# Iteration 0 of a pipelined attention and gate kernel: order of the first loads, of the last rows' processing, of the low value weights and of the scores

### What does this kernel compute?

```python
h = rms_norm(layernorm(x), norm_weight)
q, k, v = split(h @ w_qkv.T)
q, k = apply_rope(q), apply_rope(k)
k, v = concat(pm, k), concat(pm, v)
attn = softmax(where(causal, q @ k.T * scale, lowest))
x = x + (attn @ v) @ w_out.T
# second part, on y = layernorm(x), batch after batch
c = sigmoid(y_t @ wf.T + c @ uf.T + bf) * c + sigmoid(y_t @ wi.T + c @ ui.T + bi) * tanh(y_t @ wc.T + c @ uc.T + bc)
x = x + tanh(y @ wo.T + c_final @ uo.T + bo)
```

### What was edited?

The load of x_end is issued after the loads of cos and sin and no longer ahead of batch 0. Its statistics run in step 0 of iteration 0, its factors in a GpSimd chain of their own, its normalising in step 1, its transpose and its cast in step 2, its low part in step 5 as before. w_low(0) is placed ahead of the first normalise. The low part of the value weights is written in two halves in steps 1 and 2 and no longer in one piece in step 5 (semaphore counts follow). On TensorE, in iteration 0, the scores of steps 6 and 7 come ahead of the values, and project of step 7 comes ahead of the transpose of the maxima.

```diff
@@ -270,13 +270,13 @@
-            sp.dma_start(x_end[:, :], x_last).then_inc(S["ld_end"], 16)
             load_x(0)
             const_f32(sin[:, :], "sin").then_inc(S["ld_rope"], 16)
+            sp.dma_start(x_end[:, :], x_last).then_inc(S["ld_end"], 16)
             sp.dma_start(c_raw, consts_cast).then_inc(S["ld_c"], 16)
@@ -390,8 +390,20 @@
+            def factors_end():
+
+                one = slice(QT, QT + 1)
+                u = sh_u[:, one]
+                pool.wait_ge(S["end_stats"], 1)
+                G.tensor_tensor(u, sh_mv[:, one, 1], one_e2[:, one], ALU.mult).then_inc(S["pool_e"], 1)
+                pool.wait_ge(S["pool_e"], 1)
+                G.tensor_tensor(u, u, e1_e2[:, one], ALU.add).then_inc(S["pool_e"], 1)
+                pool.wait_ge(S["pool_e"], 2)
+                G.tensor_tensor(sh_r[:, one], u, expo[:, one], ALU.pow).then_inc(S["end_rstd"], 1)
+
             pool.wait_ge(S["casts_pool"], 14)
-            factors(QT + 1, 1, 0)
+            factors(QT, 1, 0)
+            factors_end()
@@ -479,8 +491,6 @@
             h_high(0, 0)
-            act.wait_ge(S["end_tr"], 1)
-            A.activation(h_end[:, 0, :], ps_sum[:, 0:P], ACT.Copy, scale=nw[:, :]).then_inc(S["end_hi"], 1)
             act.wait_ge(S["ld_wv"], 16)
@@ -514,6 +524,11 @@
                 cast(A.copy(ident_h[:, :], const("ident")))
+
+            def end_high():
+
+                act.wait_ge(S["end_tr"], 1)
+                A.activation(h_end[:, 0, :], ps_sum[:, 0:P], ACT.Copy, scale=nw[:, :]).then_inc(S["end_hi"], 1)
@@ -691,6 +706,8 @@
                         state_high(j - 3)
+                    if j == 0 and s == 2:
+                        end_high()
                     if j == 0 and s == 4:
@@ -745,12 +762,10 @@
             V.memset(ps_st[:, :, 0:SCOL], LOW_FILL).then_inc(S["filled"], 1)
-            dve.wait_ge(S["ld_end"], 16)
-            V.bn_stats(sh[:, QT, :], x_end[:, :])
             dve.wait_ge(ld_x[0], 16)
             link(V.bn_stats(sh[:, 1, :], x_sb[:, 0, D:2 * D]))
-            moments(sh, sh_mv, QT + 1).then_inc(S["h_stats"], 1)
+            moments(sh, sh_mv, QT).then_inc(S["h_stats"], 1)
@@ -759,23 +774,34 @@
+            w_low(0)
             dve.wait_ge(S["h_rstd"], 1)
             last.then_inc(S["h_xn"], 1)
-            normalise(QT, x_end[:, :]).then_inc(S["end_xn"], 1)
-            w_low(0)
             h_low(0, 0)
+            def end_stats():
+                dve.wait_ge(S["ld_end"], 16)
+                link(V.bn_stats(sh[:, QT, :], x_end[:, :]))
+                V.bn_aggr(sh_mv[:, QT, :], sh[:, QT, :]).then_inc(S["end_stats"], 1)
+
+            def end_norm():
+                dve.wait_ge(S["end_rstd"], 1)
+                normalise(QT, x_end[:, :]).then_inc(S["end_xn"], 1)
+
             def end_low():
                                        ALU.mult, ALU.subtract).then_inc(S["end_done"], 1)
+
+            def w_low_v(half):
                 dve.wait_ge(S["casts_act"], 5)
-                V.scalar_tensor_tensor(w_lo[:, 2 * DI:3 * DI], w_raw[:, 2 * DI:3 * DI], WS, w_hi[:, 2 * DI:3 * DI],
+                at = slice(2 * DI + half * 512, 2 * DI + half * 512 + 512)
+                V.scalar_tensor_tensor(w_lo[:, at], w_raw[:, at], WS, w_hi[:, at],
                                        ALU.mult, ALU.subtract).then_inc(S["casts_dve"], 1)
@@ -932,6 +958,13 @@
                         maxima(j, s - 3)
+                    if j == 0 and s == 0:
+                        end_stats()
+                    if j == 0 and s == 1:
+                        end_norm()
+                        w_low_v(0)
+                    if j == 0 and s == 2:
+                        w_low_v(1)
                     if j == 0 and s == 5:
@@ -1002,8 +1035,6 @@
             transpose_x(0)
-            pe.wait_ge(S["end_xn"], 1)
-            T.transpose(ps_sum[:, 0:P], xn0[:, QT * D:(QT + 1) * D], ident_f[:, :]).then_inc(S["end_tr"], 1)
             SPLIT = [(0, 0), (0, 1), (1, 0)]
@@ -1040,7 +1071,7 @@
                 if bj == 0 and m == 0:
-                    pe.wait_ge(S["casts_dve"], 4)
+                    pe.wait_ge(S["casts_dve"], 5)
                 if bj == 0 and m == 2:
@@ -1288,10 +1319,12 @@
                         transpose_top(j - 1, 1)
-                    if s == 7 and a:
+                    if s == 7 and a and j > 0:
                         transpose_top(j, 0)
                         project(j, p, s)
+                    if s == 7 and j == 0:
+                        transpose_top(j, 0)
                     if s == 0 and d and j - 3 == NB - 1:
@@ -1335,13 +1368,18 @@
                         out_bias(cf_bank, True)
+                    if j == 0 and s == 2:
+                        pe.wait_ge(S["end_xn"], 1)
+                        T.transpose(ps_sum[:, 0:P], xn0[:, QT * D:(QT + 1) * D], ident_f[:, :]).then_inc(S["end_tr"], 1)
+                    if j == 0 and s in (6, 7):
+                        scores_for_max(j, s - 3)
                     if s == 6 and a:
                         scores_for_max(j - 1, s + 5)
-                    if s >= 3 and a:
+                    if s >= 3 and a and (j > 0 or s < 6):
                         scores_for_max(j, s - 3)
@@ -1357,7 +1395,7 @@
                 if isinstance(j, int) and j == 2:
-                    pe.wait_ge(S["casts_dve"], 6)
+                    pe.wait_ge(S["casts_dve"], 7)
```

More of the change, by code:

```diff
@@ L169, in build @@
             "sp_tick pe_tick ld_x0 ld_x1 ld_b0 ld_b1 ld_b2 ld_b3 ld_w ld_wv ld_c ld_ident ld_rope ld_ffn ld_small ld_wo v_pm0 v_pm1 ld_end "
-            "filled casts_act casts_dve casts_pool end_xn end_tr end_hi end_done ve_ready ve_copied ve_stored "
+            "filled end_stats end_rstd pool_e casts_act casts_dve casts_pool end_xn end_tr end_hi end_done ve_ready ve_copied ve_stored "
             "h_stats h_rstd h_xn h_tr h_hi_done h_lo_done "
```

### Where does the old version spend its time?

One profiled execution on the slowest core, in us unless ns is written; L12 is line 12 of the kernel. 1 busy time (PEld: TensorE's weight loads), 2 busy tenths in 40 slices (PEclk: granted clock), 3 DMA queues, 4 the chain that ended last, 5 costly groups with the idle time before them and its releaser, 6 DMA issues.

```text
span 1131.2 us, 47261 instructions
## 1 busy us (share of the span) xinstructions
PE 1080.3 (95%) x18443; PEld 813.6 (72%) x18443; DVE 930.0 (82%) x3305; ACT 698.4 (62%) x1575; POOL 634.8 (56%) x816
## 2 busy tenths in 40 slices
PE   3879999999999999999999999999999999999996
PEld 2457777777777776777777777677777777777784
DVE  5778888888888888888888888788888888888745
ACT  3556666666666666666666666666665666666644
POOL 3545665576565647656555665555565565556420
PEclk8889999999999999999999999999999999999999
DMA  6213343332333442233333233333323333332215
GB/s 204 95 62 112 111 115 114 115 95 89 111 111 114 115 114 90 90 111 115 115 115 115 83 100 115 107 114 115 115 78 98 114 115 111 108 112 92 68 36 150
DMA packets 78031, 120.52 MB, mean 107 GB/s; under 512 B 13041, under 2 KB 35954, under 8 KB 77682
## 3 DMA queue, kind: packets, MB, share of 16 engines
q1 hardware_dynamic: 68714, 111.20, 32.5%
q10 hardware_dynamic: 9096, 6.30, 2.1%
HBM read 41.56 MB, written 8.78 MB: 45 GB/s over the span
## 4 chain that ended last, share of the span: by engine, by line
PE 59%; DVE 16%; DMA 14%; SPq 4%; issue 3%; POOL 2%; ACT 1%; DVEq 0%; POOLq 0%
PE bank_pv L1142 11%; PE bank L1034 11%; DMA rope_c<-rope_b 10%; PE bank_st L1098 8%; PE bank_sum L1179 5%; PE bank_sum L1163 4%; DVE masked L809 4%; PE bank_sm L1073 4%; PE bank L1056 3%; DMA linv_scratch<-linv 3%; SPq L312 3%; DVE linv L832 2%; DVE rope_a L798 2%; PE bank L1281 2%; PE bank L1283 2%
## 5 line engine op out<-in xcount | busy, mean ns | idle before, releaser
L407 POOL TENSOR_TENSOR qk<-rope_a,rope_c 128x512 f32<-128x512 f32 x256 | 341.0, 1332 | 312.9 <-DMA rope_c<-rope_b 288.9
L809 DVE CUSTOM_DVE_ANT_0 masked<-bank_sm,mask_q 128x132 bf16<-128x132 f32 (+1 forms) x1024 | 307.1, 355 | 17.7 <-PE bank_sm L1073 17.2
L798 DVE TENSOR_TENSOR rope_a<-bank,cos 128x512 f32<-128x512 f32 x256 | 174.1, 680 | 130.1 <-PE bank L1034 83.7
L400 POOL TENSOR_TENSOR prob<-prob 128x264 f32<-128x264 f32 x256 | 210.8, 823 | 117.1 <-ACT prob L544 108.3
L529 ACT ACTIVATE qk_h<-qk 128x512 f16<-128x512 f32 x256 | 160.4, 627 | 172.2 <-POOL qk L407 171.7
L544 ACT ACTIVATE prob<-bank_st 128x784 f32<-128x784 f32 x256 | 209.3, 817 | 59.7 <-PE bank_st L1107 58.9
L1142 PE MATMUL bank_pv<-prob,v_sb 128*64 128x256 f32 (+1 forms) x2048 | 224.8, 340 | 0.6 <-DVE raw L825 0.6
L1098 PE MATMUL bank_st<-qk 64*64 64x256 f32 (+3 forms) x4096 | 186.3, 299 | 0.4 <-issue 0.2
L1098 PEld LDWEIGHTS bank_st<-qk 64*64 64x64 f32 x4096 | 167.7, 134 | 9.6 <-issue 1.3
L799 DVE TENSOR_TENSOR rope_b<-bank,sin 128x512 f32<-128x512 f32 x256 | 173.8, 679 | 0.0
L1142 PEld LDWEIGHTS bank_pv<-prob,v_sb 128*64 128x64 f32 x2048 | 124.3, 136 | 54.4 <-issue 0.9
(11 more groups left out here) (237 smaller groups left out, 1732.1 us busy)
## 6 DMA issues: line engine op xcount, KB each, us to landing
rope_c<-rope_b SPq DMA_DIRECT2D x512, 128.0 KB, 2.3
rinv<-linv_scratch SPq DMA_DIRECT2D x124, 256.0 KB, 4.8
out<-x_sb SPq DMA_DIRECT2D x16, 256.0 KB, 3.7
linv_scratch<-linv SPq DMA_DIRECT2D x62, 64.0 KB, 2.1
x_sb<-x ACTq DMA_DIRECT2D x28, 128.0 KB, 5.5
xt<-w_qkv_t ACTq DMA_DIRECT2D x1, 1024.0 KB, 5.3
v_end<-v_end_scratch SPq DMA_DIRECT2D x64, 8.0 KB
v_sb<-pm_v SPq DMA_DIRECT2D x63, 8.0 KB
```

Source lines behind the costliest of these rows:

```text
L400: G.tensor_tensor(prob_2[:, s % 4, :, :], prob[:, s % 4, :, 0:NT - Q1], prob[:, s % 4, :, C0 + Q1:SCOL], ALU.add).then_inc(S["prob_added"], 1)
L407: G.tensor_tensor(qk[:, s, :].rearrange("p (u n) -> p u n", u=2)[:, :, 0:NT], rope_a[:, (NPAIR * j + s) % 3, :].rearrange("p (u n) -> p u ...
L798: V.tensor_tensor(rope_a[:, (NPAIR * j + s) % 3, :], proj_bank(j, s)[:, :], cos[:, :], ALU.mult)
L809: ins = V.tensor_tensor_reduce(masked[:, e, c0:c0 + n], ps_sm[:, e, c0:c0 + n], mask_q[:, c0:c0 + n], 1.0, LOWEST, ALU.add, ALU.max, top[: ...
```

### How fast was the old version?

| quantity | value |
|---|---|
| median of 3 runs | 1133.06 us |
| the profiled execution: its time, its span | 1133.03 us, 1131.2 us |
| TensorE matmul busy over the span | 1080.3 us, 95% |
| VectorE busy over the span | 930.0 us, 82% |
| TensorE busy, granted clock, 16 to 28 us | 7.34 of 12 us, 0.72 |
| TensorE busy, granted clock, 28 to 39 us | 6.98 of 11 us, 0.53 |
| TensorE busy, granted clock, 39 to 60 us | 19.98 of 21 us, 1.00 |
| TensorE busy, granted clock, 110 to 1100 us | 978.37 of 990 us, 1.00 |
| GpSimd rotation sum (L407), mean of 256 | 1332 ns |
| GpSimd chain of the norm factors in the prologue, start to end | 8.94 to 10.77 us |
| first project of batch 0 / of batch 1 starts on TensorE | 13.30 us / 38.35 us |
| VectorE idle before the rotations of steps 2 and 3 of iteration 0 | 0.98 us, 0.54 us |

### Did it help?

Change in run time: -0.37%.

| quantity | before | after |
|---|---|---|
| median | 1132.66 us (12 runs) | 1128.12 us (12 runs, 1123.58 to 1132.14) |
| ratio, with 95% interval | | 0.9963 [0.9948, 0.9979] |
| the profiled execution's span | 1131.2 us | 1125.4 us |

The kernel became 0.37% faster; with the ratio, 0.0037 x 1132.66 = 4.2 us (0.0021 to 0.0052 give 2.4 to 5.9 us). Single runs of one kernel lie 4 to 9 us apart, so the interval of a median can't resolve one microsecond. The trace shows more: TensorE carries out the same work in both kernels, and the start of the same matmul can be compared. The table gives the start of the first matmul of some projects (the first product of a pair of heads), read from the two timelines.

A forecast was written before the change was run, and what follows sets the result against it. TensorE, busy 978.37 of 990 us, bounds the steady stretch; only the first 40 us, paced by chains of waits, can move. 1.3 - 0.6 + 2.1 = 2.8 us (0.25%) gives 1130.2 us, range 1127.6 to 1132.8 us.

The forecast's parts named there:

- the three places named: Batch 0's start (+1.3 us), steps 0 to 2 (0.6 us lost) and steps 5 to 7 (+2.1 us).
- The most likely class: Whole kernel: time within 0.3% of the kernel before, chance 0.59.
- faster by over 0.3%: Whole kernel: time more than 0.3% below the kernel before, chance 0.36.
- The start: Batch 0's load, issued ahead of x_end's: at least 0.46 us gained, perhaps 1.44; counted as 1.3 us.
- The price in steps 0 to 2: About 2 us more VectorE work ahead of step 3's rotation; a half may lengthen GpSimd's sum or factors: 0.6 us lost.
- Steps 5 to 7: 1.21 us of w_lo leave the path, last project fills the 1.49 us wait: batch 1's project some 2.1 us earlier.
- an earlier recovery: TensorE's clock recovering earlier than at 38 us would add about 0.5 us; not in the sum.
- The other side: Swap and sum chain delayed over 1.5 us, lower clock 5 us or more in iteration 1: near 1134.5 us; slower, chance 0.05.

### Why was the prediction right, and where its sum was short?

The forecast was 2.8 us faster (1130.2 us, 0.25%); measured were 4.2 us (2.4 to 5.9), 1128.12 us. The direction, the range and the three places named were right. The most likely class was not the one that came: 0.37% falls into "faster by over 0.3%", which had a chance of 0.36. The interval of the medians holds 2.8 us as well as 4.2; that the sum was short is seen in the traces, where the kernel after is 4.86 us ahead at batches 2 and 3 (a batch's place is the start of its first project, the product that its first pair of heads begins with; project 6 is that of step 6 of batch 0). What was missing there is the clock, which the forecast kept out of its sum, and a part in iteration 1, which it left out.

**The main cause.** Iteration 0, where batch 0 is alone in flight, is a chain of waits, and the change takes TensorE's wait for the value weights (2.53 us before the values of step 6) and the place of the values ahead of the scores out of it. From project 6 to project 7 of iteration 0 TensorE needed 7.52 us before (27.58 to 35.10) and 4.38 us after (26.71 to 31.09): 3.14 us won, of which 0.18 are given back up to batch 1. The earlier load gives another 1.6 us. At batch 2 and 3 the changed kernel is 4.86 us ahead, and this should stay, since TensorE is busy for 977 to 978 of the 990 us that follow. The clock is not what made most of the gain. In a kernel with the weights' low part written early in two halves and TensorE's new order, but the old load order, these steps ran at half clock throughout, as before the change, and project 6 to batch 1 took 8.58 us instead of 10.77. With TensorE's waits filled by unused matmuls, so that project 7 and the values of step 7 ran at full clock in both kernels, the changed kernel was still 4.1 us ahead at batch 1, and some 2.5 us once two things are taken off (an estimate): the weight operation of step 5 took 1 us longer in the kernel before with filling, as GpSimd's sum had started 0.10 us ahead of it, and the values of step 6 ran at half clock there alone, 0.6 us.

**The start (forecast +1.3 us, measured 1.6).** The forecast lay between the issue slot (0.46 us) and half of the 2.88 us between the first statistics of x_end and of batch 0 (1.44 us). Batch 0's load, issued first, took 5.58 us from issue to statistics (0.74 to 6.32 us) and 6.75 us behind the 64 KB of x_end (1.20 to 7.95). The Trainium skill, "DMA: Bandwidth & Descriptors", section "Queues, rings and completion order", says that each DMA engine takes its queues in turn, a whole packet from one before it goes to the next. That would let the first load of a queue share the engines from the start with the weights' load on the other queue; the 1.17 us between the two times don't contradict it, but no run here tells the queues apart. With the load order alone in the kernel, batch 1 came 1.6 us earlier (36.75 against 38.35 us), so the shift passes through iteration 0, though it was less at some steps on the way (1.2 us at step 6). With the load order alone put back, the changed kernel lost 2.36 us at batch 1, because its clock also came back 5.7 us later.

**The price in steps 0 to 2 (forecast -0.6 us, measured -0.7).** The gain fell from 1.58 us at step 0 to 0.87 at step 6. The low part of the value weights, written in two halves in steps 1 and 2, met GpSimd there: its first sum took 1.49 us and a factor operation 0.77, and 1.27 and 0.20 us when the two halves were put back into step 5. Step 6 then started 0.42 us earlier, so the halves cost 0.4 of the 0.7 us; the other 0.3 were lost without the halves as well (1.57 us ahead at step 0 and 1.22 at step 6 with the load order alone). The Trainium skill, "SBUF — State Buffer", section "Who interferes with whom", says that a VectorE operation with two inputs in SBUF and a GpSimd operation that reads SBUF exclude each other, and that the one which starts later is blocked. The traces agree, both ways round: with the undivided weight operation first, it took 1.21 us and the sum 2.01; with the sum 0.10 us ahead, the sum took 1.26 us and the weight operation 2.25.

**Steps 5 to 7 (forecast +2.1 us, measured 3.0, of which 2.2 without the clock).** The work that the forecast put at 2.1 us was sized rightly. Up to batch 1 the gain is 3.83 - 0.87 = 2.97 us, and it is 10.77 - 8.58 = 2.19 us where the clock stayed at half, as in the kernel before. The waits were foreseen, the new one for the copied maxima too (0.52 us of ScalarE). The other 0.8 us is the clock, and this is the term that was missing from the sum: the values of step 7 took 0.77 us at full clock instead of 1.42 at half, 0.65 us of it. The forecast named an earlier recovery, with 0.5 us, but kept it out of the sum as a chance; full clock was back at 33.1 instead of 38.3 us. What brings it back is not shown: between 28 and 39 us TensorE was busy for 9.05 us after and for 6.98 before, but for 10.32 us in a kernel with the early halves and filled waits, where it came back only at 37.1 us.

**Iteration 1 (forecast nothing, measured 1.0 us).** The gain grew from 3.83 us at batch 1 to 4.86 at batch 2: 0.47 us in step 0 and 0.4 us in step 3. The forecast ended its count at batch 1. The 0.47 us goes with the clock and not with the placing: step 0 took 2.54 to 2.73 us in the three kernels with full clock back 1.4 us or more ahead of batch 1 (after, and both of before and after with filled waits), 3.12 to 3.20 where it came back within 0.5 us of its start (before among them), and 3.45 to 3.75 where it came back 1.9 to 2.5 us behind that start. The 0.4 us seems to go with the new order: step 3 took 3.81 us before, 3.38 to 3.44 in all five kernels with the new order, and 3.39 to 3.71 in the other five. In the kernel before TensorE waited 0.51 us for ScalarE's copy of the maxima in this step:

```profile
...
50.22 0.34 PE L1073 MATMUL bank_sm<-qk_h 64*64 64x68 f16 x8 [0.51 <-ACT top_t L559]
...
```

and in the changed kernel it did not. That the maxima's earlier place does it is read from the traces, not tried by itself. So of the 4.86 us some 1.3 are the clock's (0.8 and 0.5, an estimate) and some 3.6 the placing's.

**Parts that are not a sum.** The forecast added the weights' move and the new order as if each had a share of its own. They remove the same wait. At half clock throughout, project 6 to batch 1 took 10.77 us before, 9.46 with the new order alone, 8.62 with the early halves alone (and unused matmuls in TensorE's waits) and 8.58 with both: the order adds nothing to the halves. With the load early, halves and old order reach batch 1 at 34.51 us and halves and new order at 34.52; the order without the halves reaches it at 35.21, and neither at 36.75. In the medians only the whole (0.9963 [0.9948, 0.9979]) and load with order (0.9971 [0.9953, 0.9988]) are clear of 1. How the 4.2 us divide between the three parts is settled no better than that.

**The other side.** What could have turned the forecast the other way was over 1.5 us of delay on swaps and sums and a longer stretch of half clock in iteration 1. The first was 0.7 us; the second didn't come: half clock lasted 6.8 us at the end of iteration 1 in both kernels.

### What carries over to other kernels?

In a pipelined kernel whose steady part is bound by one engine, the first iteration is a separate kernel: it waits for chains, and what a shorter wait wins there stays, as far as medians can show it (4.9 us at batch 3, 2.4 to 5.9 us at the end). Look at which late, one-off operation stands ahead of the first use of its result, and either make it early or put independent work ahead of the use; the two do the same, so expect one gain and not two. Where medians scatter by several microseconds, follow the start of one matmul per iteration through the traces: it shows where the gain is made, to some 0.3 us, or 1 us behind a stretch in which the clock changes. Then look at which clock each piece of work had before a difference is put down to the change.

### What did the runs show of the hardware?

- VectorE's weight operation and GpSimd's sum excluded each other, and 0.1 to 0.3 us of start time decided which of them paid: 2.01 or 2.04 us instead of 1.27 for the sum, or 2.25 us instead of 1.21 for the weights. So a change that moves one of the two against the other can win or lose up to 1 us here.
- TensorE's return to full clock in iterations 0 and 1 came at 29.9 to 39.4 us in eleven traces that differ in the prologue and iteration 0 alone, and several had it for 3.4 us before and lost it again. Whatever work it caught took half or double the time (six matmuls of a project, by the spacing of their starts: 0.65 or 1.28 us). With the halves and the new order in both, project 6 to batch 1 took 8.58 us at half clock and 7.80 with full clock for the values of step 7. So about 1 us of the position of batch 1 in a single trace is not the kernel's.
